# Stacked coordinates, 32x32 tiles in a recurrence, and fewer products on zeros in a group norm

## The chip, the cores and the metric

The kernel is written for one Trainium2 chip and runs on one of its cores. A core has five engines that work side by side, each through its own list of instructions in order: TensorE (PE; its weight loads are shown as PEld), VectorE (DVE), ScalarE (ACT), GpSimd (POOL) and SyncE (SP), which here only issues DMAs. They meet through semaphores. The metric is the device time of one execution in microseconds (us), and less is better.

## What is computed

The input is `x`, 16 images of 16x16 pixels with 32 channels, in fp32. Three stages, each added to its input:

```
x = x + deform(group_norm(x))          # 3x3 convolution to 64 channels gives two coordinates
                                       # per pixel and channel; bilinear samples of the channel
t = tokens(x)                          # 16 x 256 x 32
t = t + attention(layer_norm(t))       # softmax(n n^T / sqrt(32)) n, per image
t = t + rnn(layer_norm(t))             # y_s = sigmoid(batch_norm(W n)_s + V y_(s-1)), 256 steps
```

The group norm has 32 groups over 32 channels, so each channel of each image has its own mean and variance.

## The kernel before, in words

The order of the work on each engine is written out by hand, call by call, at the end of each engine's block (`@block.tensor` from line 854, `@block.vector` from line 1243, `@block.scalar` from line 515). A call waits on semaphores for its inputs and its buffers.

**Group norm.** The input comes in two halves `h`. For each: `group_sums` (VectorE) adds over a row, `means` (TensorE) adds over rows, `group_centre` (VectorE) subtracts, `group_squares` (ScalarE) squares, `group_square_sums` (VectorE) and `variances` (TensorE) add again, `group_inverse` (ScalarE, through logarithm and exponential) and `group_root` (VectorE) give the inverse deviation. Meanwhile `columns` (TensorE) transposes the centred pixels, and `normalise_columns(q)` (VectorE) writes them, scaled, as input of the convolution for quad `q` (four images; four quads). Between these calls TensorE runs `keep_clock`: products of a tile of zeros, whose results nobody reads.

**Convolution and coordinates.** `convolve(q, dy)` are three taps on TensorE, `coordinates(q)` and `clip_coordinates(q)` (VectorE) make both pixel coordinates of every channel, fp32, in `coord`: partitions 0 to 63 hold the first, 64 to 127 the second, for two channel halves of 32. `high_halves(q)` (ScalarE) rounds to fp16 in `high`, `low_halves(q)` (VectorE) puts what is left, as fp16, in `low`.

**Slots.** There are 16, four (`OCTS`) of each quad, each for eight channels. `spread_coords(slot, k)` (TensorE) copies coordinate `k` of the slot's channels to 16 partitions each, by products of a 0/1 matrix with `high` and then `low`, added up in PSUM; the slices have 32 partitions. `distances(slot, k)` (ScalarE) makes the distance from the partition's own row or column, and `negative_hats` and the first operand of `products` (VectorE) make of it the weights of the bilinear sample. `inner_sums(slot)` (TensorE) sums over one axis with the images, `products` multiplies with the other axis' weights, `outer_sums(slot)` sums these. `images(h)` (TensorE), `copy_images(h)` (ScalarE) and `diagonal_images(slot)` (GpSimd) lay the pixels out for it. Each of the two kinds of PSUM bank, for a spread `k` and for the inner sums, is there once. `add_samples(q)` closes the stage for a quad.

**Attention.** Per quad: layer norm (`centre`, `squares`, `variance`, `root`, `normalise`), `tokens`, `split_tokens`, `scores`, `exponentials`, `row_sums`, `attend` and on VectorE `reciprocals`, `scale_attention` and `add_residual`. The last turns the tokens into the order of the recurrence: position in the chunk, quad, chunk.

**Recurrence.** 256 steps are cut in 64 chunks of four, all chunks run side by side from a guess, and the pass is repeated four times with the end of the chunk before as start. So there are 14 steps, 13 of them with a product: `lay_inputs` (VectorE) writes the inputs in a bank, `recurrent` (TensorE) adds `V y`, a sigmoid (ScalarE) closes the step. Two chains, each of two quads, take turns. `project(q)` is the product with `W` ahead of it. `W` and `V` stand four times on the diagonal of a 128x128 matrix, zeros elsewhere.

**Constants.** GpSimd and VectorE make them at the start. `turn_sums` copies a tile of GpSimd's (`sum16`) to another order for `outer_sums`, `double_spread` doubles a part of the 0/1 matrix for the spreads, `centring` and `groups_of_partitions` make two small matrices.

Of the kernel before, what the change touches and what calls it, by code (L numbers as in the profile page):

```python
# [29 lines left out]
ALU = mybir.AluOpType  # L30
# [6 lines left out]
P = 128  # L37
# [13 lines left out]
def conv_attn_rnn_kernel(nc, x, conv_w, conv_b, ffn_w, ffn_v, gamma, beta, out):  # L51
# [10 lines left out]
    with ExitStack() as ctx:  # L62
# [60 lines left out]
        low = sb("low", [P, QUADS, QB * M], F16)  # L123

# [110 lines left out]
        spread_ready = [sem(f"spread_ready{k}") for k in range(2)]  # L235
        dist_done = [sem(f"dist_done{k}") for k in range(2)]
# [97 lines left out]
        def _(sp):  # L334
# [104 lines left out]
        def _(act):  # L439
# [79 lines left out]
            group_inverse(1)  # L519
            copy_columns(0)  # L520
            copy_columns(1)
            high_halves(0)
            copy_images(0)
            copy_weights()
            distances(0, 1)
            distances(0, 0)
            distances(1, 1)
            copy_images(1)
            distances(2, 1)
            high_halves(1)  # L530
            distances(1, 0)
            distances(3, 1)
            distances(2, 0)
            distances(4, 1)
            distances(3, 0)
            high_halves(2)
            distances(5, 1)
            distances(4, 0)
# [6 lines left out]
            squares(0, 0)  # L545
            distances(9, 1)
            distances(8, 0)
            root(0, 0)
            distances(9, 0)
            distances(10, 1)  # L550
            copy_tokens(0)
            high_halves(3)
            distances(11, 1)
            distances(10, 0)
            squares(0, 1)
            distances(12, 1)
            distances(11, 0)
            root(0, 1)
            distances(12, 0)
            distances(13, 1)  # L560
            distances(13, 0)
            copy_tokens(1)
            distances(14, 1)
            distances(14, 0)
            squares(0, 2)
            distances(15, 1)
# [3 lines left out]
            exponentials(0, 1)  # L570
            copy_tokens(2)
            exponentials(1, 0)
# [6 lines left out]
            copy_tokens(3)  # L579
            exponentials(3, 0)  # L580
            exponentials(3, 1)
            root(1, 0)
            squares(1, 1)
            squares(1, 2)
            root(1, 1)
# [36 lines left out]
        def _(pe):  # L622
# [90 lines left out]
            def spread_coords(slot, k):  # L713
# [141 lines left out]
            keep_clock(1)  # L855
            means(0)
            keep_clock(1)
# [3 lines left out]
            keep_clock(1)  # L861
            keep_clock(1)
            keep_clock(1)
            columns(0)
            means(1)
            keep_clock(1)
            keep_clock(1)
            keep_clock(1)
            keep_clock(1)
            variances(0)  # L870
            keep_clock(1)
            keep_clock(1)
            keep_clock(1)
            keep_clock(1)
            keep_clock(1)
            columns(1)
            token_columns(0)
            token_columns(1)
            variances(1)
# [4 lines left out]
            turn_weights()  # L884
            convolve(1, 1)
            images(0)
            convolve(1, 2)
            spread_coords(0, 1)
            spread_coords(0, 0)
            images(1)  # L890
            spread_coords(1, 1)
            inner_sums(0)
            spread_coords(1, 0)
# [559 lines left out]
```

## Time and profile before

| | us |
|---|---|
| median of 3 runs | 118.13 (118.08 to 118.18) |
| the profiled execution | 118.23 |
| its span, first to last instruction | 115.8 |
| busy: TensorE, VectorE, ScalarE, GpSimd | 104.8, 90.1, 74.1, 18.3 |

The span is shorter than the time by what lies around the program. A row of the timeline gives the start in us from the span's start, the length, the engine, the line of the kernel, the operation, its output and inputs, their shapes, how many instructions were put together (x), and in brackets the idle time before it and what ended it. A matmul of fp32 data appears as two instructions.

### The profile page before, as it was taken

What the parts mean: (1) busy time and instruction counts of PE and PEld (TensorE: products, weight loads), DVE (VectorE), ACT (ScalarE), POOL (GpSimd) and SP (SyncE); (2) the same over time, 40 slices, a digit from 0 to 9 for tenths busy, and PEclk for the clock granted to TensorE, in tenths of its full rate; (3) what the DMA queues carried; (4) which work ended last, traced back from release to release, by engine and by line L of the source; (5) the groups of instructions that cost most, each with busy time, mean ns of one, the idle gap of its engine ahead of it and who ended that gap; (6) DMA issues with size and microseconds to landing.
All of it is one profiled execution on the core that took longest, in us unless ns stands there. A gap on an engine that the chain in (4) does not pass through costs nothing.

```text
span 115.8 us, 3260 instructions
## 1 busy us (share of the span) xinstructions
PE 104.8 (90%) x1321; PEld 56.4 (49%) x1321; DVE 90.1 (78%) x190; ACT 74.1 (64%) x124; POOL 18.3 (16%) x47
## 2 busy tenths in 40 slices
PE   5999999999999999999999999999998779777950
PEld 2346764553343544434444354555664368555630
DVE  6339979638795895989799869499999997775663
ACT  4002650799689778899978796838854951666620
POOL 7885044479000000000000000000000001000000
PEclk9999999999999999999999999999999999999995
DMA  0456400000000000000000000000000000000044
GB/s 10 114 129 100 66 6 6 0 0 3 6 0 0 6 0 6 0 8 0 0 6 0 6 0 6 0 0 6 0 0 0 6 3 0 0 0 0 0 91 91
DMA packets 8181, 1.95 MB, mean 17 GB/s; under 512 B 7912, under 2 KB 7912, under 8 KB 8168
## 3 DMA queue, kind: packets, MB, share of 16 engines
q1 hardware_dynamic: 7640, 1.63, 6.9%
q8 instruction: 10, 0.16, 0.6%
q10 hardware_dynamic: 528, 0.13, 0.5%
q14 instruction: 3, 0.02, 0.1%
HBM read 1.23 MB, written 0.52 MB: 15 GB/s over the span
## 4 chain that ended last, share of the span: by engine, by line
issue 61%; PE 26%; ACT 6%; DVE 3%; POOL 3%; POOLq 1%; DVEq 0%
PE inner_bank L629 9%; PE pair_banks L1027 6%; PE sum_norm_banks L698 5%; POOL xb L427 3%; ACT ys L597 2%; ACT hats L487 2%; PE pair_banks L664 2%; PE inner_bank L1036 1%; ACT ends L597 1%; PE inner_bank L676 1%; PE inner_bank L654 1%; POOLq L62 1%; DVE pair_banks L1376 0%; PE pair_banks L708 0%; ACT xs L468 0%
## 5 line engine op out<-in xcount | busy, mean ns | idle before, releaser
L487 ACT ACTIVATE hats<-pair_banks,hat_mid 128x1024 f32<-128x1024 f32 x32 | 34.0, 1110 | 6.7 <-PE pair_banks L708 6.7
L1192 DVE SCALAR_TENSOR_TENSOR prod<-hats,inner_bank 128x512 f32<-128x512 f32 x32 | 20.7, 683 | 5.1 <-PE inner_bank L746 4.9
L746 PE MATMUL inner_bank<-hats,xb 32*32 32x256 f32 x512 | 17.5, 380 | 0.6 <-DVE prod L1192 0.5
L1184 DVE TENSOR_SCALAR hats<-hats 128x1024 f32<-128x1024 f32 x16 | 10.9, 689 | 3.2 <-ACT hats L487 3.2
L629 PE MATMUL inner_bank<-warm 128*128 128x512 f16 x35 | 11.1, 480 | 1.3 <-DVE warm L1070 1.3
L698 PE MATMUL sum_norm_banks<-xc,conv_wt 128*128 128x512 f32 x24 | 12.2, 618 | 0.0
L746 PEld LDWEIGHTS inner_bank<-hats,xb 32*32 32x32 f32 x512 | 7.8, 104 | 8.9 <-DVE prod L1192 4.8
L435 POOL TENSOR_TENSOR brstd<-bve,neg_half 128x1 f32<-128x1 f32 x1 | 0.6, 556 | 68.0 <-DVE bve L1363 68.0
L763 PE MATMUL sum_norm_banks<-prod,sum 128*32 128x256 f32 x128 | 9.8, 390 | 0.2 <-DVE prod L1192 0.2
L708 PE MATMUL pair_banks<-high,spread 32*128 32x256 f16 (+1 forms) x96 | 9.7, 310 | 0.0
L1376 DVE TENSOR_SCALAR pair_banks<-sum_norm_banks,gmv,bscale 128x256 f32<-128x256 f32 x13 | 7.1, 551 | 3.1 <-ACT ys L597 1.6
L1027 PE MATMUL pair_banks<-ys,wv_t 128*128 128x128 f32 x40 | 7.4, 307 | 1.9 <-ACT ys L597 1.4
L708 PE MATMUL pair_banks<-low,spread 32*128 32x256 f16 (+1 forms) x96 | 8.9, 303 | 0.0
L708 PEld LDWEIGHTS pair_banks<-high,spread 32*128 32x128 f16 x96 | 4.0, 91 | 8.1 <-issue 6.4
L597 ACT ACTIVATE ys<-pair_banks,gb 128x128 f32<-128x128 f32 x18 | 5.7, 366 | 2.9 <-PE pair_banks L1027 2.9
L1027 PEld LDWEIGHTS pair_banks<-ys,wv_t 128*128 128x128 f32 x40 | 5.5, 188 | 3.8 <-ACT ys L597 3.3
L451 ACT ACTIVATE sq<-xn 128x512 f32<-128x512 f32 x2 | 1.3, 630 | 9.4 <-DVE xn L1110 9.4
L629 PEld LDWEIGHTS inner_bank<-warm 128*128 128x128 f16 x35 | 4.0, 123 | 6.7 <-issue 3.9
L1227 DVE RECIPROCAL rden<-inner_bank 128x256 f32<-128x256 f32 x4 | 7.0, 1754 | 0.2
L427 POOL TENSOR_TENSOR xb<-xs,mask 128x128 f32<-128x128 f32 x16 | 6.5, 438 | 4.2 <-ACT xs L468 4.2
L698 PEld LDWEIGHTS sum_norm_banks<-xc,conv_wt 128*128 128x128 f32 x24 | 3.8, 189 | 3.7 <-issue 3.7
L763 PEld LDWEIGHTS sum_norm_banks<-prod,sum 128*32 128x32 f32 x128 | 2.6, 108 | 5.6 <-issue 3.6
(175 smaller groups left out, 174.8 us busy)
## 6 DMA issues: line engine op xcount, KB each, us to landing
xr<-in_x_dram SPq DMA_DIRECT2D x2, 256.0 KB
xt<-in_x_dram SPq DMA_DIRECT2D x8, 64.0 KB, 2.5
out_dram<-result SPq DMA_DIRECT2D x3, 128.0 KB, 2.1
wc<-in_L_conv_W_dram SPq DMA_DIRECT2D x2, 72.0 KB, 5.3
out_dram<-result ACTq DMA_DIRECT2D x1, 128.0 KB, 2.6
cb<-in_L_conv_b_dram SPq DMA_DIRECT2D x4, 0.1 KB, 2.8
w_nat<-in_L_ffn_W_dram SPq DMA_DIRECT2D x4, 4.0 KB, 1.7
v_nat<-in_L_ffn_V_dram SPq DMA_DIRECT2D x4, 4.0 KB, 1.6
```

The source lines that it names most:

```text
L427: pool.tensor_tensor(xb[:, slot, :, :, :], src, msk, ALU.mult).then_inc(xb_done, 1)
L487: act.activation(hats[:, slot % HBUF, k, :, :, :].rearrange("p h b m -> p (h b m)"), pair[1 - k][:, :], ACT.Abs, bias=hat_mid[:, 0:1]).the ...
L597: act.activation(states(k, s)[:, chain(c), :], pre(i if turn else 1, c).rearrange("p (q c) -> p q c", c=NCH), ACT.Sigmoid, bias=gb[:, 1:2] ...
L629: pe.matmul(G[1][:, :], warm[:, 0:P], warm[:, :], start=True, stop=True)
L698: ins = pe.matmul((RB if q == 0 else MA)[:, :], conv_wt[:, dy, :], xc[:, q * QB:(q + 1) * QB, dy:dy + HH, :].rearrange("p b r m -> p b (r ...
L708: return pe.matmul(pair[1 - k][:, half * 512 + i * n:half * 512 + (i + 1) * n], spread[rows, o, first:first + 8, :].rearrange("p c r -> p ...
L746: ins = pe.matmul(G[i][outs, :].rearrange("p (h b m) -> p h b m", h=2, b=2)[:, :, half, :], xb[rows, slot, j, :, :].rearrange("p c r -> p ...
L763: ins = pe.matmul(RB[j * C:(j + 1) * C, 0:T].rearrange("p (h m) -> p h m", h=2), sum16[:, j // 2, o, :], prod[:, slot % 2, j // 2, :, j % ...
L1027: return pe.matmul(dst, wv_t[:, 1, :], src, start=False, stop=True, skip_group_check=True)
L1184: dve.tensor_scalar(h, h, 1.0, 0.0, ALU.subtract, ALU.min).then_inc(hat_done, 1)
L1192: dve.scalar_tensor_tensor(out=prod[:, slot % 2, i].rearrange("p h b m -> p h (b m)"), in0=hats[:, slot % HBUF, 0, :, 2 * i:2 * i + 2, :]. ...
L1376: dve.tensor_scalar(dst.rearrange("p g (q c) -> p g q c", c=NCH), step_inputs(s).rearrange("p (g q) c -> p g q c", g=CHAINS), gmv[:, 0:1], ...
```

## The change

It has five parts.

1. SyncE copies `high` and `low` of quads 1 to 3 by DMA into a tile `stack`, in which each 64 partitions hold the high and the low part of one channel half, for each coordinate. `spread_coords` of slots 4 to 15 then takes one product with 64 rows in place of two with 32 rows. Slots 0 to 3 stay as they were.
2. `recurrent` and `project` take four products of 32x32, one for each copy on the diagonal, in place of one of 128x128.
3. Of the seventeen single `keep_clock` calls in the group norm four stay; the eighteen at the start stay.
4. `scale_attention` writes its result in the order of the recurrence, and `add_residual` reads it straight.
5. The orders of TensorE, VectorE and ScalarE are others. On VectorE `turn_sums` and `double_spread` stand first.

```diff
+        stack = sb("stack", [P, 2, QUADS, QB * M], F16)
...
+            for q in range(1, QUADS):
+                for part in range(2):
+                    sp.wait_ge((high_done, low_done)[part], q + 1)
+                    for k in (1, 0):
+                        for half in range(2):
+                            to, at = (2 * half + part) * C, (2 * k + half) * C
+                            sp.dma_start(stack[to:to + C, k, q, :], (high, low)[part][at:at + C, q, :]).then_inc(stacked[k][q], 16)
             sp.wait_ge(result_done, OUT_HALF)
...
-                if slot % OCTS == 0:
-                    pe.wait_ge(low_done, q + 1)
+                o = slot % OCTS
+                if slot == 0:
+                    pe.wait_ge(low_done, 1)
+                elif slot % OCTS == 0:
+                    pe.wait_ge(stacked[k][q], 4 * 16)
+                n = QB * M // (2 - k)
                 for i in range(2 - k):
-                    for part in range(2):
+                    if q == 0:
+                        for part in range(2):
+                            for half in range(2):
+                                ins = spread_part(slot, k, part, half, i, n)
+                    else:
+                        first = 4 * i if k == 0 else 0
                         for half in range(2):
-                            ins = spread_part(slot, k, part, half, i, QB * M // (2 - k))
+                            rows = slice(2 * half * C, 2 * (half + 1) * C)
+                            ins = pe.matmul(pair[1 - k][:, half * 512 + i * n:half * 512 + (i + 1) * n],
+                                            spread[rows, o, first:first + 8, :].rearrange("p c r -> p (c r)"),
+                                            stack[rows, k, q, i * n:(i + 1) * n], start=True, stop=True,
+                                            skip_group_check=True)
...
-                pe.matmul(projected(q).rearrange("p (s c) -> p s c", s=CHUNK), wv_t[:, 0, :], n2s[:, :, q, :],
-                          start=True, stop=True).then_inc(wx_ready, 1)
+                for j in range(QB):
+                    r = slice(j * C, (j + 1) * C)
+                    ins = pe.matmul(projected(q)[r, :].rearrange("p (s c) -> p s c", s=CHUNK), wv_t[r, 0, r], n2s[r, :, q, :],
+                                    start=True, stop=True, skip_group_check=True)
+                ins.then_inc(wx_ready, 1)
...
-                return pe.matmul(dst, wv_t[:, 1, :], src, start=False, stop=True, skip_group_check=True)
+                for j in range(QB):
+                    r = slice(j * C, (j + 1) * C)
+                    ins = pe.matmul(dst[r], wv_t[r, 1, r], src[r], start=False, stop=True, skip_group_check=True)
+                return ins
...
-                dve.tensor_tensor(attn[:, q, :], G[0][:, 0:T], rden[:, q, :], ALU.mult).then_inc(attn_scaled, 1)
+                dve.tensor_tensor(attn[:, q, :].rearrange("p (s c) -> p c s", s=CHUNK), G[0][:, 0:T].rearrange("p (c s) -> p c s", s=CHUNK),
+                                  rden[:, q, :].rearrange("p (c s) -> p c s", s=CHUNK), ALU.mult).then_inc(attn_scaled, 1)
...
-                by_step = (t[:, q, :].rearrange("p (c s) -> p s c", s=CHUNK) for t in (attn, t1))
-                dve.tensor_tensor(t2[:, :, q, :], *by_step, ALU.add).then_inc(t_done[1], 1)
+                dve.tensor_tensor(t2[:, :, q, :], attn[:, q, :].rearrange("p (s c) -> p s c", s=CHUNK),
+                                  t1[:, q, :].rearrange("p (c s) -> p s c", s=CHUNK), ALU.add).then_inc(t_done[1], 1)
```

The new orders up to the sixth slot, several calls to a line. TensorE, behind the first eighteen fills:

```
means(0); columns(0); means(1); variances(0); columns(1); keep_clock(1) x4
token_columns(0); variances(1); token_columns(1); convolve(0, 0); convolve(0, 1); convolve(0, 2)
convolve(1, 0); images(0); convolve(1, 1); convolve(1, 2); spread_coords(0, 1); turn_weights()
images(1); spread_coords(1, 1); spread_coords(0, 0); convolve(2, 0); inner_sums(0)
spread_coords(2, 1); spread_coords(1, 0); convolve(2, 1); convolve(2, 2); inner_sums(1)
spread_coords(2, 0); spread_coords(3, 1); outer_sums(0); outer_sums(1); inner_sums(2)
spread_coords(4, 1); spread_coords(3, 0); convolve(3, 0); convolve(3, 1); spread_coords(4, 0)
spread_coords(5, 1); inner_sums(3); convolve(3, 2); spread_coords(6, 1); spread_coords(5, 0)
outer_sums(2); inner_sums(4); spread_coords(7, 1); spread_coords(6, 0); outer_sums(3); inner_sums(5)
```

VectorE:

```
turn_sums(); double_spread(); group_sums(0); group_centre(0); group_sums(1); group_square_sums(0)
group_centre(1); grid_points(); group_square_sums(1); group_root(0); normalise_columns(0)
normalise_columns(1); group_root(1); coordinates(0); normalise_columns(2); clip_coordinates(0)
low_halves(0); coordinates(1); clip_coordinates(1); normalise_columns(3); negative_hats(0)
negative_hats(1); products(0, 0); products(0, 1); centring(); low_halves(1); negative_hats(2)
products(1, 0); products(1, 1); coordinates(2); products(2, 0); clip_coordinates(2)
```

ScalarE:

```
group_squares(0); group_squares(1); group_inverse(0); sort_weights(); copy_columns(0); copy_columns(1)
group_inverse(1); high_halves(0); copy_images(0); distances(0, 1); copy_weights(); copy_images(1)
distances(1, 1); distances(0, 0); high_halves(1); distances(2, 1); distances(1, 0); distances(2, 0)
distances(3, 1); distances(4, 1); distances(3, 0); high_halves(2); distances(4, 0); distances(5, 1)
```

Later, `split_tokens(1)` and `(2)` come sooner, `groups_of_partitions` comes ahead of the fourth reciprocals, and `low_halves(3)` and `high_halves(3)` come earlier.

## Rows read from the trace of the kernel before

**Rows 1.** Chain that ended last, front: start us, us, what ran.

```profile
8.45 0.14 PE sum_norm_banks L638 x2
...
15.57 3.64 PE sum_norm_banks L698 x8
...
22.04 0.56 PE pair_banks L708 x6
```

**Rows 2.** Timeline, VectorE and GpSimd, front: start us, us, what [idle before].

```profile
6.73 1.05 DVE L1106 TENSOR_REDUCE gn_sum<-xr 128x32 f32<-128x512 f32 x1 [2.62 <-DMA xr<-in_x_dram]
...
7.65 0.32 POOL L401 TENSOR_SCALAR_AFFINE_SELECT sum<-sum 128x128 f32<-128x128 f32 x1
...
8.63 0.69 DVE L1110 TENSOR_TENSOR xn<-xr,sum_norm_banks 128x512 f32<-128x512 f32 x1 [0.86 <-PE sum_norm_banks L638]
...
11.45 0.68 DVE L1110 TENSOR_TENSOR xn<-xr,sum_norm_banks 128x512 f32<-128x512 f32 x1
...
14.49 0.69 DVE L1163 TENSOR_TENSOR xc<-pair_banks,gn_rstd 128x512 f32<-128x512 f32 x1
```

**Rows 3.** Timeline, one slot in mid-run: inner sums, then products.

```profile
44.94 1.09 PE L746 MATMUL inner_bank<-hats,xb 32*32 32x256 f32 x32
...
46.08 1.28 DVE L1192 SCALAR_TENSOR_TENSOR prod<-hats,inner_bank 128x512 f32<-128x512 f32 x2 [1.30 <-PE inner_bank L746]
```

**Rows 4.** Instructions of line 746: ns min/median/max, first and last start.

```profile
L746 PE MATMUL inner_bank<-hats,xb x512: 374/374/398, 24.5 to 70.4; 32*32 32x256 f32 x171
```

**Rows 5.** Windows: length, busy us PE, PEld, DVE, ACT, POOL, clock, DMA.

```profile
42.00:70.00 28.00, 27.37 (x553) 12.71 (x560) 24.17 (x46) 24.49 (x34) 0.00 (x0) 1.00 0.01 3
```

**Rows 6.** Page's costliest groups, ScalarE: busy, mean ns, idle before it.

```profile
L487 ACT ACTIVATE hats<-pair_banks,hat_mid 128x1024 f32<-128x1024 f32 x32 | 34.0, 1110 | 6.7 <-PE pair_banks L708 6.7
```

**Rows 7.** Chain of work that ended last, one step of the recurrence.

```profile
99.61 0.50 PE pair_banks L1027 x2
...
100.14 0.38 ACT ys L597
```

**Rows 8.** Timeline, the two copies that move, and GpSimd beside one.

```profile
14.61 1.29 POOL L418 TENSOR_TENSOR xcs<-xn,gn_rstd 128x512 f32<-128x512 f32 x1 [3.77 <-DVE gn_rstd L1154]
...
15.10 0.88 DVE L1128 COPY spread<-spread 128x256 f16<-128x256 f16 x1
...
26.50 0.66 DVE L1134 COPY sum<-sum 64x128 f32<-64x128 f32 x2
```

**Rows 9.** Timeline, TensorE: spreads as pair and alone, and what follows.

```profile
40.39 0.39 PE L708 MATMUL pair_banks<-high,spread 32*128 32x512 f16 x4
...
41.00 1.13 PE L698 MATMUL sum_norm_banks<-xc,conv_wt 128*128 128x512 f32 x2
...
42.05 1.09 PE L746 MATMUL inner_bank<-hats,xb 32*32 32x256 f32 x32
...
58.09 0.28 PE L708 MATMUL pair_banks<-high,spread 32*128 32x256 f16 x2
...
58.63 1.09 PE L746 MATMUL inner_bank<-hats,xb 32*32 32x256 f32 x32
```

**Rows 10.** Timeline, SyncE's queue: one of sixteen small loads.

```profile
14.62 0.42 SPq L353 DMA_DIRECT2D w_nat<-in_L_ffn_W_dram  x1
```

**Rows 11.** DMA issues: size of each, median us from issue to landing.

```profile
w_nat<-in_L_ffn_W_dram SPq DMA_DIRECT2D x4, 4.0 KB, 1.7
```

**Rows 12.** Groups by line, VectorE, attention: busy us, mean ns, idle before.

```profile
L1237 DVE TENSOR_TENSOR t<-attn,t 128x256 f32<-128x256 f32 x4 | 2.6, 656 | 0.1
...
L1232 DVE TENSOR_TENSOR attn<-inner_bank,rden 128x256 f32<-128x256 f32 x4 | 1.7, 424 | 0.1
```

**Rows 13.** Timeline, TensorE: eight instructions on four tiles of 128x32.

```profile
12.06 0.25 PE L645 MATMUL sum_norm_banks<-block,gn_sq 128*32 128x8 f32 x8
```

**Rows 14.** Busy time by window, the run's end.

```profile
109.60:113.00 3.40, 1.93 (x12) 1.17 (x11) 2.40 (x7) 1.25 (x4) 0.00 (x0) 1.00 0.36 77
...
113.00:115.80 2.80, 0.19 (x2) 0.09 (x2) 0.92 (x3) 0.00 (x0) 0.00 (x0) 0.50 0.42 94
```

More of the change, by code:

```diff
@@ L235, in conv_attn_rnn_kernel @@
         spread_ready = [sem(f"spread_ready{k}") for k in range(2)]
+        stacked = [[sem(f"stacked{k}_{q}") for q in range(QUADS)] for k in range(2)]
         dist_done = [sem(f"dist_done{k}") for k in range(2)]
@@ L850, in project @@
                 pe.wait_ge(ln_done[1], q + 1)
[L851 to L852 removed]
+                for j in range(QB):
[3 more added lines that the diff above has]
+                ins.then_inc(wx_ready, 1)
             keep_clock(WARM - 4)
[L855 removed]
             means(0)
+            columns(0)
+            means(1)
+            variances(0)
+            columns(1)
             keep_clock(1)
@@ L860, in _ @@
             keep_clock(1)
[L861 to L876, printed above, removed]
             token_columns(0)
+            variances(1)
             token_columns(1)
-            variances(1)
             convolve(0, 0)
@@ L917, in _ @@
             spread_coords(6, 0)
-            convolve(3, 2)
+            outer_sums(3)
             inner_sums(5)
@@ L1241, in statistics @@
                 dve.bn_stats(bst[:, f, :], S[:, f * 512:(f + 1) * 512]).then_inc(wx_stats, 1)
+            turn_sums()
+            double_spread()
             group_sums(0)
@@ L1251, in _ @@
             normalise_columns(0)
-            double_spread()
+            normalise_columns(1)
             group_root(1)
-            centring()
-            normalise_columns(1)
+            coordinates(0)
             normalise_columns(2)
-            normalise_columns(3)
-            coordinates(0)
             clip_coordinates(0)
@@ L1262, in _ @@
             clip_coordinates(1)
+            normalise_columns(3)
             negative_hats(0)
             negative_hats(1)
-            turn_sums()
             products(0, 0)
             products(0, 1)
+            centring()
+            low_halves(1)
+            negative_hats(2)
             products(1, 0)
-            low_halves(1)
             products(1, 1)
-            negative_hats(2)
+            coordinates(2)
+            products(2, 0)
+            clip_coordinates(2)
             negative_hats(3)
-            coordinates(2)
-            clip_coordinates(2)
-            products(2, 0)
+            negative_hats(4)
             products(2, 1)
             products(3, 0)
-            negative_hats(4)
+            low_halves(2)
             products(3, 1)
+            coordinates(3)
             negative_hats(5)
-            add_samples(0)
-            low_halves(2)
             products(4, 0)
@@ L1285, in _ @@
             negative_hats(6)
-            coordinates(3)
-            negative_hats(7)
+            add_samples(0)
             products(5, 0)
             products(5, 1)
+            clip_coordinates(3)
+            negative_hats(7)
+            negative_hats(8)
             products(6, 0)
             products(6, 1)
-            negative_hats(8)
-            clip_coordinates(3)
+            low_halves(3)
             negative_hats(9)
@@ L1340, in _ @@
             add_residual(2)
+            groups_of_partitions()
             reciprocals(3)
```

96 lines of the change are left out of this document (47 added, 49 removed).

## The prediction

> **What bounds the kernel now.** I read the chain of work that ended last first, then the timeline by stage, then busy time by window. The chain splits the run in three.
>
> Up to 22 us TensorE is on the chain in one queue: fills (products on zeros), transposes, sums, eight instructions of convolution from 15.57, and the first spread of coordinates at 22.04 [rows 1]. Under that queue lies a second chain, input DMA to VectorE to group statistics: the first sum starts when half the input lands at 6.73, the first centring at 8.63, the second half's at 11.45, the first normalised columns at 14.49 [rows 2].
>
> From 24 to 72 us sixteen slots run one after another: inner sums on TensorE, two products on VectorE, and again inner sums, since both use one pair of banks. One turn takes at least 46.08 - 44.94 + 1.28, so about 2.45 us [rows 3]; the sixteen came 3 apart on average, (70.4 - 24.5)/15.3 [rows 4]. In 42 to 70 us TensorE is busy 27.4 of 28, ScalarE 24.5, VectorE 24.2 [rows 5]: three engines near their limits, so a saving on one returns a part of itself. ScalarE's halves of a hat, 1.1 each, waited 6.7 us for spreads in the whole run [rows 6].
>
> From 98 us the recurrence is a pure latency chain: TensorE 0.50, ScalarE 0.38, and two hand-overs of 0.03, 0.94 together, thirteen times [rows 7].
>
> **Part 1: the front.** VectorE now begins with `turn_sums` and `double_spread`, ahead of `group_sums(0)`. `turn_sums` waits for the third write of the tile by GpSimd, which ends at 7.65 + 0.32 = 7.97 [rows 2]; the input is there at 6.73. GpSimd's list is unchanged, and VectorE takes its list in order, so everything behind it waits. The two copies took 0.66 together; the spread copy took 0.88 when it ran, and that one ended at 15.98, just behind a GpSimd operation that ended at 15.90 [rows 8]. I read this as waiting for GpSimd and bound the copy between 0.33 (one of the 64x128 copies) and 0.88; 0.6, since in the new place GpSimd's operations are short (0.32). So `group_sums(0)` starts at about 9.2 instead of 6.73: +2.5, bounds 2.2 and 2.8.
>
> Of that, some comes back. The sum was ready at 7.78, but `means(0)` ran at 8.45, behind fills [rows 1], and the centring came 0.85 after the sum; with the fills gone I take 0.45 (the weights and the product still have to run): -0.4. The second half's data no longer has to be waited for. Adding VectorE's row durations in order, 9.2 + 1.05 + 0.45 + 0.69 + 1.06 + 1.02, less some 0.2 of overlap, puts the second centring at 13.25 against 11.45, +1.8. From there to the first normalised columns the list is the same: 16.3, and the convolution can start at 17.05 against 15.57, +1.5, since before it had to wait for the queue, not for its data. `turn_weights` (0.22) has moved behind, so the first spread comes at about 23.1 against 22.04, +1.1. `double_spread` (0.88) and `centring` also no longer stand between the columns, which hides in TensorE's queue.
>
> **Part 2: the first slots.** Here I walked the three lists of the new order with row durations: 0.9 for a convolution tap [rows 1], 1.1 for a pair of hats' half on ScalarE [rows 6], 1.05 for inner sums and 1.28 for products [rows 3]. TensorE: spread(0,1) 23.1, weights, then `images(1)` at 24.05 (it waits for the second coordinates, 23.3 + 0.7), spread(1,1) and spread(0,0) to 25.7, `convolve(2,0)` to 26.6, and only then `inner_sums(0)`, two later than before (24.5). ScalarE: hats (0,1) to 24.8, two copies to 25.7, (1,1) to 26.8, (0,0) to 27.8. So the first products start at 27.9 against 27.2, when `turn_sums` (0.66) still stood in front of them: +0.7. TensorE then does two more taps, and inner sums 1 start at 30.1, 2 at 33.1 (before 32.9), 3 at 37.3 (35.55), since two taps of quad 3 and the wait for hats (3,0), 36.8, stand ahead of it, 4 at 40.5 (39.4) and 5 at 43.0 (42.05 [rows 9]), with all convolutions finished. I carry +1.0; bounds 0 (the copy is short, and the queue closes up) and +1.8 (the lateness of slot 3 stays).
>
> **Part 3: stacked coordinates, slots 4 to 15.** Half as many products per slot (12 to 6). The gain is smaller than half: before, the two coordinates' spreads used different rows of the array and ran side by side; a pair issued together held TensorE from 40.39 to 41.00, 0.61, for twelve instructions [rows 9]. Stacked, each coordinate takes all the rows and the two run one after the other; two streams of 0.21 remain, as before, plus the same 0.2 of hand-over, so 0.54: -0.07. A lone spread of the first coordinate held it 58.63 - 58.09 = 0.54 [rows 9] and drops two of its four turns of 0.11: -0.22. And ScalarE gets its tile 0.2 sooner where it waits. Between 0.07 and 0.22 for each of ten late slots I take 0.12, nearer the pair, as most are pairs: -1.2, bounds 0 (side by side anyway) and -2.2.
>
> The 24 DMAs cost SyncE 0.42 each, and one of the nearest kind lands 1.7 after its issue [rows 10, 11]. Four issues and a landing are 3.4 us behind `low_halves`. In my walk, quad 1's low halves are ready at 30.1, spread(4,1) wants its rows at 34.2 and its share lands at 32.8; the later quads have more. So they cost nothing; without that cover it would be up to 3.4 a quad. SyncE's queue has nothing else until the store at 110.
>
> **Part 4: attention.** `scale_attention` now scatters its output and `add_residual` reads one operand out of order instead of two. The add took 656 ns with two such reads, the multiply 424 with none [rows 12]. The row supports 0.1 saved on the add; no row shows a scattered write, so the multiply pays between 0 and 0.23. Three of four quads are hidden behind the next row sums; the last is on the path. I take +0.1 and -0.1: 0, bounds -0.23 and +0.13. By the Trainium skill, "SBUF — State Buffer" (section "Door 1: The DMA port swizzle", its note on lines), an access that leaves its 16-byte line pays; by that rule the scattered write pays about what the add saves, so the sum would be the same 0 at best. `groups_of_partitions` (0.16) fits before the fourth reciprocal.
>
> **Part 5: the recurrence.** A 128x128 product with its weights took 0.50 on the chain. For four 32x32 tiles of 128 columns there is no row. One bound: 32 instructions on eight 32x32 tiles with 256 columns, four turns of each tile, took 1.09, and one instruction 0.374 [rows 3, 4]: (1.09 - 0.374)/3 = 0.24 a turn, 0.12 at half the columns; two turns are 0.12 + (0.374 - 0.12) = 0.37, with the issue of the tiles 0.02 to 0.05 more, so 0.40. The other: eight instructions on four column tiles, two turns of 8 columns, took 0.25 [rows 13]; 120 more columns add 0.11 a turn: 0.47. I take 0.43, nearer the first, whose tiles have the same shape: 0.07 saved, thirteen times, -0.9; bounds -0.4 and -1.3. VectorE lays the step's inputs (0.55) once the second chain's state of the step before is out; at a step of 0.87 that is ready just ahead of the product, and it would bind below 0.85. `project(3)` gives 0.05.
>
> **Sum.** The profiled execution has a span of 115.8 and took 118.23, the three runs a median of 118.13; the 2.4 around the span stay. +1.0 - 1.2 + 0 - 0.9 - 0.05 = -1.15: 117.1.
>
> **Rivals.**
> *TensorE's clock falls in the group norm.* Thirteen of seventeen fills go, and TensorE stands idle from the end of the first fills at 8.45 to past 10. The granted clock was 1.00 (2.4 GHz) in 42 to 70 us [rows 5] and still in 109.6 to 113.0, where TensorE was busy 1.93 of 3.40; behind that it fell to 1.2 GHz [rows 14]. The new group norm looks no busier. If it falls while transposes, fills and sums (about 2.9 us of work ahead of the convolution) run, they take twice as long, and some 1.6 reaches the convolution: 118.6, slower. It decides from a loss of 1.4. Against it: four fills are left, and transposes keep coming. The Trainium skill, "TensorE: Matmul & The Clock Gate" (section "HAM oscillation"), says idle gaps between bursts send the engine back to the lower clock; by that rule this rival would be the likeliest, at 118.6.
> *Stacking returns nothing*, as the spreads already ran side by side and the other engines close the gap: 117.1 + 1.2 = 118.3, no change.
> *The slots tighten more*: slot 5 is level instead of late: 116.1. For it: ScalarE's 6.7 us of waits for spreads, and all convolutions done early.
> *The clock falls in the recurrence*, as only four of the array's sixteen tiles work: two passes double, +0.25 in each of thirteen steps: about 120.5. Against it: slots with small tiles kept 2.4 GHz.
>
> **Chances.** Forecast 0.42, clock in the front 0.22, stacking returns nothing 0.15, tighter slots 0.14, clock in the recurrence 0.07. Under 0.2% (0.24 us) is about what cannot be told from no change. Faster: 0.38 + 0.14 + 0.04 + 0.04 = 0.60; the same 0.12; slower 0.28. The range from 115.6 to 118.9 holds the first four without their tails; the likeliest one's own is 116.2 to 117.9.
>
> **What would show it.** `group_sums(0)` near 9.2; the convolution near 17; `inner_sums(5)` near 43; late slots at 2.65 apart; recurrence steps of 0.87 instead of 0.945; the granted clock 2.4 GHz from 8 to 113. Wrong if the clock row shows 1.2 in the front, if the pairs of spreads still hold TensorE 0.61, or if ScalarE then waits for a stacked tile's DMA.

## The result and the profile after

The changed kernel took 121.81 us (median of 4 runs, 120.85 to 122.41) against 118.16 (118.08 to 118.21): ratio 1.030, 95% interval 1.023 to 1.037. It is slower, where the prediction said 117.1. The runs of the changed kernel differ by their mean granted clock, 0.974 in the fastest and 0.959 to 0.964 in the others; the profiled execution is the fastest, with a span of 118.4.

The page's row of TensorE and of its granted clock, in forty slices of the span of the changed kernel:

```profile
PE   5963899999998999999999999999999769776850
PEclk9999769999999999999999999999999999999995
```

TensorE's third to fifth slice are now 6, 3 and 8, and right behind the 3 the clock goes to 7 and 6. By windows (length; busy us of PE, PEld, DVE, ACT, POOL; clock; DMA share; GB/s):

```profile
8.00:13.20 5.20, 1.99 (x14) 1.61 (x14) 4.58 (x8) 0.63 (x1) 2.17 (x8) 1.00 0.62 106
13.20:16.60 3.40, 3.40 (x21) 2.55 (x22) 3.20 (x9) 1.74 (x5) 0.56 (x1) 0.50 0.07 9
```

TensorE worked 1.99 of 5.20 us at 2.4 GHz; then the granted clock was 1.2 GHz for 3.4 us in which it was busy throughout. The same two windows of the kernel before were all work at full clock:

```profile
8.00:13.20 5.20, 5.20 (x41) 3.40 (x39) 4.25 (x7) 1.63 (x4) 2.13 (x8) 1.00 0.62 106
13.20:16.60 3.40, 3.40 (x31) 2.79 (x30) 2.72 (x7) 1.58 (x7) 1.29 (x1) 1.00 0.06 9
```

The timeline of VectorE in the front of the changed kernel answers to [rows 2, 8]:

```profile
7.98 0.57 DVE L1149 COPY sum<-sum 64x128 f32<-64x128 f32 x2 [3.88 <-POOL sum L410]
8.58 0.35 DVE L1143 COPY spread<-spread 128x256 f16<-128x256 f16 x1
8.84 1.00 DVE L1121 TENSOR_REDUCE gn_sum<-xr 128x32 f32<-128x512 f32 x1
10.40 0.69 DVE L1125 TENSOR_TENSOR xn<-xr,sum_norm_banks 128x512 f32<-128x512 f32 x1 [0.56 <-PE sum_norm_banks L647]
...
12.91 0.67 DVE L1125 TENSOR_TENSOR xn<-xr,sum_norm_banks 128x512 f32<-128x512 f32 x1
```

VectorE stood for 3.88 us until GpSimd's write, made its two copies, and began the first sum at 8.84 instead of 6.73. The second centring came at 12.91 instead of 11.45. TensorE behind it, answering to [rows 1]:

```profile
9.98 0.38 PE L647 MATMUL sum_norm_banks<-gn_sum,block 128*128 128x32 f32 x2 [2.14 <-DVE gn_sum L1121]
...
13.69 1.97 PE L673 MATMUL pair_banks<-ident,xn 128*128 128x128 f32 x8
15.45 1.62 PE L638 MATMUL inner_bank<-warm 128*128 128x512 f16 x4
...
18.25 3.60 PE L707 MATMUL sum_norm_banks<-xc,conv_wt 128*128 128x512 f32 x8
...
24.39 0.39 PE L717 MATMUL pair_banks<-high,spread 32*128 32x512 f16 x2
```

TensorE stood for 2.14 us until the first sum was there. After the clock had fallen, eight transposes took 1.97 us and four fills 1.62; the convolution starts at 18.25 where the same view of the kernel before has 15.50, the first spread at 24.39 for 21.97. The first spread of stacked coordinates waited for its DMA, and ScalarE for the spread:

```profile
29.71 2.66 SPq L367 DMA_DIRECT2D stack<-high  x4
32.41 3.50 SPq L367 DMA_DIRECT2D stack<-low  x4
...
36.40 0.39 PE L745 MATMUL pair_banks<-stack,spread 64*128 64x512 f16 x2 [0.51 <-DMA stack<-low]
...
36.83 1.11 ACT L496 ACTIVATE hats<-pair_banks,hat_mid 128x1024 f32<-128x1024 f32 x1 [1.27 <-PE pair_banks L745]
```

After that a pair of stacked spreads holds TensorE 46.95 - 46.41 = 0.54. In the kernel before it was 0.61 in [rows 9], but 46.52 - 45.97 = 0.55 for another pair, whose first row and whose successor are these:

```profile
45.97 0.39 PE L708 MATMUL pair_banks<-high,spread 32*128 32x512 f16 x4
...
46.52 0.70 PE L788 MATMUL sum_norm_banks<-ln_root,block 128*128 128x256 f32 x2
```

The stacked pair and its successor:

```profile
46.41 0.61 PE L745 MATMUL pair_banks<-stack,spread 64*128 64x512 f16 x6
46.95 0.63 PE L785 MATMUL sum_norm_banks<-prod,sum 128*32 128x256 f32 x6
```

The sixteen inner sums ran from 28.3 us where [rows 4] have 24.5. The attention's two lines on VectorE, for [rows 12]; the scaling went from 424 to 615 ns, the add from 656 to 637:

```profile
L1252 DVE TENSOR_TENSOR t<-attn,t 128x256 f32<-128x256 f32 x4 | 2.5, 637 | 0.1
L1247 DVE TENSOR_TENSOR attn<-inner_bank,rden 128x256 f32<-128x256 f32 x4 | 2.5, 615 | 0.3 <-PE inner_bank L857 0.2
```

And two steps of the recurrence in the chain that ended last, for [rows 7]:

```profile
102.77 0.38 ACT ys L606
103.14 0.08 issue
103.22 0.46 PE pair_banks L1041 x8
...
103.70 0.38 ACT ys L606
104.07 0.05 issue
104.12 0.46 PE pair_banks L1041 x8
...
104.61 0.38 ACT ys L606
```

TensorE's part fell from 0.50 to 0.46, the step from 0.945 to 0.92.

### The profile page after: what moved, and what is told of

Its sections match the earlier page's. It is cut to its first block, busy times and chain, and to the rows that moved or that the text cites. A ratio compares the mean times of both kernels' runs of the same rounds, so it can differ in the third digit from the quotient of the medians.

```text
span 118.4 us, 3474 instructions
## 1 busy us (share of the span) xinstructions
PE 102.6 (87%) x1416; PEld 50.8 (43%) x1416; DVE 90.0 (76%) x190; ACT 74.6 (63%) x124; POOL 18.8 (16%) x47
## 3 DMA queue, kind: packets, MB, share of 16 engines
q1 hardware_dynamic: 8792, 2.41, 9.2%
## 4 chain that ended last, share of the span: by engine, by line
issue 61%; PE 14%; POOL 11%; DVE 7%; ACT 4%; POOLq 1%; DVEq 0%
POOL xb L436 6%; PE pair_banks L1041 5%; POOL spread L403 3%; ACT ys L606 2%; PE sum_norm_banks L707 2%; PE pair_banks L673 2%; DVE gn_sum L1121 2%; PE inner_bank L1051 1%; PE inner_bank L638 1%; ACT ends L606 1%; PE inner_bank L663 1%; DVE gn_sq L1130 1%; DVE xn L1125 1%; DVE xc L1178 1%; PE sum_norm_banks L652 1%
## 5 line engine op out<-in xcount | busy, mean ns | idle before, releaser
L707 PE MATMUL sum_norm_banks<-xc,conv_wt 128*128 128x512 f32 x24 | 11.7, 609 | 0.2 <-ACT xs L477 0.2
L638 PE MATMUL inner_bank<-warm 128*128 128x512 f16 x22 | 8.2, 549 | 1.3 <-DVE warm L1085 1.3
L745 PE MATMUL pair_banks<-stack,spread 64*128 64x256 f16 (+1 forms) x72 | 8.1, 310 | 0.6 <-DMA stack<-low 0.5
L1041 PE MATMUL pair_banks<-ys,wv_t 32*32 32x128 f32 x160 | 6.5, 275 | 2.3 <-ACT ys L606 1.8
L745 PEld LDWEIGHTS pair_banks<-stack,spread 64*128 64x128 f16 x72 | 2.6, 94 | 8.0 <-issue 4.2
L1041 PEld LDWEIGHTS pair_banks<-ys,wv_t 32*32 32x32 f32 x160 | 3.4, 103 | 5.2 <-ACT ys L606 4.0
L638 PEld LDWEIGHTS inner_bank<-warm 128*128 128x128 f16 x22 | 2.9, 136 | 5.6 <-issue 3.9
L830 PE MATMUL pair_banks<-n_hl 32*128 32x256 f16 x96 | 4.8, 269 | 0.0
```

The source lines that it names most:

```text
L638: pe.matmul(G[1][:, :], warm[:, 0:P], warm[:, :], start=True, stop=True)
L707: ins = pe.matmul((RB if q == 0 else MA)[:, :], conv_wt[:, dy, :], xc[:, q * QB:(q + 1) * QB, dy:dy + HH, :].rearrange("p b r m -> p b (r ...
L745: ins = pe.matmul(pair[1 - k][:, half * 512 + i * n:half * 512 + (i + 1) * n], spread[rows, o, first:first + 8, :].rearrange("p c r -> p ( ...
L1041: ins = pe.matmul(dst[r], wv_t[r, 1, r], src[r], start=False, stop=True, skip_group_check=True)
```

## The experiments

All ran against the kernel before, which stayed between 118.00 and 118.58 us in all of its runs beside them, with a clock of at least 0.987. Where a kernel's clock fell in some of its runs, those runs are given one by one, since they are what is studied; a ratio is then that of the runs that kept the clock. "Fills" are the products on zeros.

**e1_fills_back.** On TensorE, with the four behind `columns(1)` kept:

```
+ keep_clock(1)
  means(0)
+ keep_clock(1) x7
  columns(0); means(1)
+ keep_clock(1) x4
  variances(0)
+ keep_clock(1) x5
  columns(1)
```

> The kernel after the change with the 17 products on zeros put back between the steps of the group norm; nothing else is touched, turn_sums and double_spread stay first on VectorE. Theory C (clock): without the fills the granted clock fell to 1.2 GHz from 13.2 to 16.6 us, which by the rows cost about 1.6 us in the profiled run (columns(1) took 1.97 us and four fills took 1.62 us at the low clock) and more in the runs with a mean clock of 0.96. With the fills it stays at 2.4 GHz up to the end of the attention: first convolution at about 16.7 us instead of 18.25, and a time near 119.3 us instead of 121.8. Theory V (VectorE's order): the loss is the first sum, at 8.84 instead of 6.73 us; the fills return nothing, the time stays at 121 us or above, because PE then does the fills ahead of columns(1).

Measured: 120.22, 120.25 and 120.32 us at a clock of 0.989 to 0.992, 121.83 and 122.11 at 0.974 and 0.975; ratio of the former 1.017 (1.015 to 1.019). The fills alone don't hold the clock once the first sum is late, and at a full clock 2 us of loss stay. Neither theory alone fits: both causes are there.

**e2_vector_back.**

```
- turn_sums(); double_spread()      (ahead of group_sums(0))
  normalise_columns(0)
+ double_spread()
  ...
+ turn_sums()
  products(0, 0)
```

> The kernel after the change with turn_sums and double_spread put back to where they were on VectorE (turn_sums ahead of the first product, double_spread behind the first normalised columns); the fills stay out. Theory C: the first sum comes at 6.7 us and the steps behind it about 2 us sooner, so PE idles a little less, but the clock still falls within the group norm; time 119 to 120.5 us, mean clock still below 0.98. Theory V: the sum is the whole loss of the front; the first convolution comes at 16 us and the time is 118.0 to 118.6 us, with the clock where it may be.

Measured: 117.32 and 117.66 us at a clock of 1.000 and 0.989, 119.89 and 120.42 at 0.976 and 0.967. Without fills the clock falls in some executions and not in others; where it holds, this kernel is faster than the one before.

**e3_both_back.** Both edits above.

> The kernel after the change with both put back: the 17 fills, and VectorE's old order in the group norm. What is left of the change is the stacking by DMA, the 32x32 tiles, the scattered scaling and the new order of the spreads and products. If theories C and V together are the cause, the front is that of the kernel before (first convolution at about 15.6 us) and the gains that the trace shows stand alone: slots 5 to 15 shorter by 0.9 us, the recurrence by 0.25 us, the scaling longer by 0.3 us: 117.2 us. Rival S: the wait of the spread of slot 4 for its stacked rows and the new order cost as much as they return; then 118.2 us or above.

Measured: 118.74 us (118.41 to 118.88), clock at least 0.987 in all six runs; ratio 1.0042 (1.0028 to 1.0056). The clock holds, but 0.5 us of loss is left, on the side of rival S.

**e4_before_no_fills.** The kernel before with the edit of the first experiment reversed, four fills behind `columns(1)`.

> The kernel before the change with the 17 fills taken out of the group norm and four put behind columns(1), as the change does; all else as before. Theory C: the granted clock falls to 1.2 GHz somewhere between 9 and 17 us, the first convolution comes 1 to 2 us later than 15.57 us, and the time is 119.2 to 120.5 us. Theory V: the clock does not fall, or its fall costs nothing because VectorE sets the group norm; 118.0 to 118.3 us.

Measured in twelve runs: five at 117.84 to 118.14 (clock 0.988 to 1.000; ratio 0.9981, 0.9969 to 0.9994), two at 119.64 and 119.73 (0.974, 0.978), five at 120.87 to 121.17 (0.964 to 0.966). The fills' absence alone does it, with VectorE's order untouched. Its profile is of an execution of 121.17:

```profile
8.00:11.50 3.50, 1.85 (x12) 1.45 (x12) 2.55 (x4) 0.63 (x1) 2.10 (x8) 1.00 0.56 104
11.50:18.40 6.90, 6.64 (x41) 5.38 (x41) 4.43 (x10) 1.73 (x5) 1.27 (x1) 0.51 0.23 33
```

Idle at full clock, then 6.9 us of work at half speed, about 3 us lost. Where the clock holds, the fills cost about 0.2 us (118.18 - 117.98, the medians).

**e5_before_vector_first.** The kernel before with the second edit reversed.

> The kernel before the change with turn_sums and double_spread alone put first on VectorE; the 17 fills stay. Theory V: the first sum starts at about 8.8 us instead of 6.73 and that is carried to the end, less what the two copies cost where they stood (0.6 to 0.9 us there, in part beside waits): 119.3 to 120.2 us at a full clock. Rival: the group norm has room, since VectorE also waits for PE and ScalarE there, and the later sum is caught up by the fourth inner sums: 118.1 to 118.6 us.

Measured: 119.73 and 119.76 us at a clock of 0.988 and 0.990, 121.43 and 121.45 at 0.976; ratio of the former two 1.013 (119.75/118.26). The late sum is not caught up: 1.5 us reach the end. It also leaves TensorE idle until the late sum, and the clock falls in half of the runs, 17 fills or not; that the idle time is the reason is argued here and tested in e12_more_fills.

**e6_before_tiles.** In the kernel before:

```
- return pe.matmul(dst, wv_t[:, 1, :], src, ...)
+ for j in range(QB):
+     r = slice(j * C, (j + 1) * C)
+     ins = pe.matmul(dst[r], wv_t[r, 1, r], src[r], ...)
+ return ins
```

and the same in `project`.

> The kernel before the change with the 32x32 diagonal tiles alone, in the recurrence and in the projection. Theory T: as the trace of the changed kernel shows it, a step takes 0.92 instead of 0.945 us, 13 steps or 0.3 us in all, so 117.8 to 117.9 us. The prediction on record had 0.9 us (117.25). Rival: four small products instead of one cost PE's queue as much as the shorter product saves: 118.1 to 118.2 us.

Measured: 118.22 against 118.26, ratio 0.9997 (0.9987 to 1.0006). No gain that can be measured.

**e7_before_stacked.** The kernel before, with the new `spread_coords`, the tile `stack` and SyncE's 24 DMAs of the change.

> The kernel before the change with the stacked coordinates alone (the DMAs into stack and one product in place of two from the fifth slot), in the old order of the instructions. Theory G (gain): the spreads of slots 4 to 15 release PE earlier, worth 0.9 us as between the slots 5 and 15 of the changed kernel, and the spread of slot 4 waits for its rows by less than that: 117.2 to 117.8 us. Rival W (wait): the rows of slot 4 land some 4 us after low_done, as in the changed kernel, where PE waited 0.5 us and ScalarE 1.3 us for them; the old order has less other work to put there, and the wait eats the gain: 118.1 to 119.0 us.

Measured: 124.30 to 126.49 us, +7.7 in the median. The direction is rival W's; its size is far beyond it. In the old order the last quad's low halves come late. SyncE, TensorE and the window behind, in this kernel:

```profile
58.22 2.49 SPq L367 DMA_DIRECT2D stack<-low  x4
```

```profile
60.82 1.04 PE L745 MATMUL pair_banks<-stack,spread 64*128 64x512 f16 x6 [4.15 <-DMA stack<-low]
```

```profile
60.00:67.00 7.00, 6.18 (x68) 2.24 (x76) 2.94 (x6) 3.93 (x6) 0.00 (x0) 0.51 0.05 14
```

TensorE waits 4.15 us for four issues and a landing, and the next 7 us run at 1.2 GHz. All waits for these rows are 5.8 us together; the run of 124.30 us, with a mean clock of 0.986, lost 6.0. So the DMAs are hidden only in an order that brings the coordinates forward.

**e8_before_scattered.** In the kernel before:

```
- dve.tensor_tensor(attn[:, q, :], G[0][:, 0:T], rden[:, q, :], ALU.mult)
+ dve.tensor_tensor(attn[:, q, :].rearrange("p (s c) -> p c s", s=CHUNK), G[0][:, 0:T].rearrange("p (c s) -> p c s", s=CHUNK),
+                   rden[:, q, :].rearrange("p (c s) -> p c s", s=CHUNK), ALU.mult)
```

and `add_residual` reading `attn` in the order of the steps.

> The kernel before the change with the scaling of the attention writing in the order of the steps (strided) and the residual's sum reading it plainly, alone. Theory: the scaling takes 0.615 instead of 0.424 us and the sum 0.637 instead of 0.656; two or three of the four are on the path of the attention, so 0.2 to 0.5 us later: 118.4 to 118.7 us. The prediction on record had nothing (118.1 to 118.2), with VectorE's gaps between the reciprocals and the scaling as the cover.

Measured: 118.50, ratio 1.0019 (1.0009 to 1.0028), about 0.24 us lost, in the theory's range.

```profile
L1237 DVE TENSOR_TENSOR t<-attn,t 128x256 f32<-128x256 f32 x4 | 2.6, 652 | 0.1
L1232 DVE TENSOR_TENSOR attn<-inner_bank,rden 128x256 f32<-128x256 f32 x4 | 2.5, 614 | 0.1
```

The scattered write costs 190 ns an instruction, the read put straight returns 4.

**e9_no_extra_fills.** As e3_both_back, without the four fills behind `columns(1)`.

> The kernel after the change with VectorE's old order in the group norm and exactly the 17 fills of the kernel before, without the four that the change has behind columns(1). The run with both put back and these four kept took 118.74 us at a full clock; four fills are 0.86 us at that clock and stood ahead of the second variances. Theory: they were most of what was left of the loss, and stacking, tiles and order now show their gain: first convolution at 15.5 us, 117.7 to 118.0 us, faster than before the change by 0.2 to 0.4%. Rival: PE has room behind columns(1), the four cost nothing, and the loss of 0.5 us lies in the new order of the slots: 118.5 to 118.8 us.

Measured: 117.94, ratio 0.9979 (0.9966 to 0.9991). The four fills were the loss of e3_both_back; the rival falls.

**e10_plain_scaling.** The same, with the edit of e8_before_scattered reversed.

> As the kernel without the four extra fills, and with the scaling of the attention and the residual's sum as before the change as well; of the change there remain the stacking by DMA, the tiles and the order of the slots. Theory: the scattered scaling costs 0.24 us here too, as it did in the kernel before: 117.4 to 117.75 us, the fastest kernel with a steady clock. Rival: with the later reciprocals of this order the scaling lies beside other work, and the time equals that of the kernel without the four extra fills.

Measured: 117.51, ratio 0.9934 (0.9916 to 0.9951): faster than both kernels.

**e11_unstacked.** As e9_no_extra_fills, with the old `spread_coords` and without the DMAs.

> As the kernel without the four extra fills, with the plain spreads of high and low halves put back and the DMAs into stack taken out, in the new order of all engines. This takes the stacking apart from the order. Theory G: the order alone gives nothing and the stacked spreads are worth 0.9 us from slot 5 on, less the wait of slot 4: this kernel takes 0.5 to 1.0 us more than the stacked one, so 118.3 to 118.9 us. Rival O: the order is what gains, the stacking pays for its own wait and no more: this kernel takes the same time as the stacked one or less, 117.4 to 117.9 us.

Measured: 119.48, ratio 1.0097 (1.0083 to 1.0112), 1.5 us more than the stacked kernel. Stacking is worth more than either theory gave it; rival O falls.

**e12_more_fills.** The changed kernel with the 17 fills and ten more ahead of `means(0)`, without the four.

> The kernel after the change, turn_sums and double_spread still first on VectorE, with the 17 fills back in their places, ten more ahead of the first means and the four behind columns(1) taken out. Theory: the clock fell in some runs of the kernels with VectorE's new order and 17 fills because PE stood idle for the 2 us by which the first sum came late; ten fills of 0.21 us cover that, so every run keeps 2.4 GHz and the price of the order stands alone: 119.2 to 119.6 us with little spread. Rival: the falls have nothing to do with that idle time; some runs still show 121 us and more, at a mean clock below 0.98.

Measured: 119.34 (119.32 to 119.57), ratio 1.0096 (1.0081 to 1.0111), clock at least 0.990 in all four runs:

```profile
8.00:13.20 5.20, 4.91 (x30) 2.79 (x29) 4.58 (x8) 0.63 (x1) 2.10 (x8) 1.00 0.64 108
13.20:16.60 3.40, 3.40 (x32) 2.65 (x30) 3.21 (x9) 1.77 (x5) 0.50 (x1) 1.00 0.07 9
```

With TensorE kept at work for 4.91 of 5.20 us the fall is gone, as the theory has it, and the price of VectorE's order stands alone.

**e13_no_tiles.** As e10_plain_scaling, with the edit of e6_before_tiles reversed.

> The kernel with plain scaling (stacking, tiles and new order of the slots; old group norm; 117.51 us) with the full 128x128 products put back in the recurrence and the projection. Theory Z: the tiles are worth nothing in time, as in the kernel before, where they changed 118.26 to 118.22; this kernel takes 117.4 to 117.6 us. Rival T: the shorter step seen in the traces (0.92 instead of 0.945 us, thirteen times) counts here: 117.7 to 117.9 us.

Measured: 117.44, ratio 0.9928 (0.9913 to 0.9944), against 0.9934 with the tiles. Theory Z. The chain that ended last shows where part of a shorter step goes, first without tiles, then with them, in the steps of the last pass that also turn a finished step out:

```profile
107.82 0.75 PE pair_banks L1049 x4
108.57 0.22 PE inner_bank L1058 x2
108.79 0.73 PE pair_banks L1049 x4
```

```profile
107.39 0.64 PE pair_banks L1054 x16
108.03 0.37 PE inner_bank L1064 x2
108.40 0.57 PE pair_banks L1054 x16
```

There the transposes of the output take 0.37 instead of 0.22 behind the tiles. From the first sigmoid to the last state the trace still has 0.2 us less with tiles. The medians of the two kernels don't show it, and in the kernel before the interval of e6_before_tiles leaves at most 0.15 us; where it goes is open.

**e14_turn_sums_first.** As e10_plain_scaling, with `turn_sums()` alone moved ahead of `group_sums(0)`.

> The kernel with plain scaling, with turn_sums alone put first on VectorE; double_spread stays behind the first normalised columns. Theory P: the delay is turn_sums, which waits for GpSimd's third write at 7.97 us and takes 0.57; the first sum comes at 8.5 us instead of 6.7, and nearly all of the 1.4 us remains: 118.5 to 119.0 us, in some runs more by a fall of the clock. Rival D: double_spread carries a good part, since it stands ahead of the first sum too; then 117.8 to 118.3 us.

Measured: 118.87, ratio 1.0056 (1.0040 to 1.0072), 1.36 us more than without the move. The delay is nearly all `turn_sums`; theory P.

```profile
7.99 0.57 DVE L1162 COPY sum<-sum 64x128 f32<-64x128 f32 x2 [3.89 <-POOL sum L410]
8.59 1.02 DVE L1134 TENSOR_REDUCE gn_sum<-xr 128x32 f32<-128x512 f32 x1
```

**e15_order_alone.** The kernel before with the new order of TensorE, VectorE and ScalarE behind the group norm, and nothing else.

> The kernel before the change with the new order of the instructions on TensorE, VectorE and ScalarE from the group norm's end on, and nothing else: plain spreads, full products in the recurrence, plain scaling, the 17 fills and VectorE's old group norm. Theory: the order is made for stacked spreads and costs 0.8 to 1.1 us without them: 119.0 to 119.4 us. Rival: it costs nothing, and the 119.48 us of the unstacked kernel came from tiles and scattered scaling: 118.1 to 118.6 us.

Measured: 118.98, ratio 1.0063 (1.0050 to 1.0076), just under the theory's range. Its sixteen inner sums, and those of e13_no_tiles, which differs by the stacking:

```profile
L748 PE MATMUL inner_bank<-hats,xb x512: 374/374/398, 25.6 to 71.2; 32*32 32x256 f32 x171
```

```profile
L768 PE MATMUL inner_bank<-hats,xb x512: 371/374/400, 25.9 to 70.1; 32*32 32x256 f32 x171
```

The order issues the first inner sums 1.1 us later than [rows 4] and then takes 71.2 - 25.6 = 45.6; with stacking they take 70.1 - 25.9 = 44.2. The products behind them, first in the kernel before, then with the new order:

```profile
L1192 DVE SCALAR_TENSOR_TENSOR prod<-hats,inner_bank x32: 680/681/689, 27.2 to 72.1; 128x512 f32<-128x512 f32 x32
```

```profile
L1194 DVE SCALAR_TENSOR_TENSOR prod<-hats,inner_bank x32: 680/684/690, 27.2 to 72.9; 128x512 f32<-128x512 f32 x32
```

The first product starts at 27.2 in both, the last 0.8 later: the order loses its time within the slots, not ahead of them. What stacking returns lies for the most part in the five turns from the tenth slot to the fifteenth, 0.97 us shorter than in this run. There spreads stand by themselves, not in pairs. Stacked, such a spread, of a first coordinate, and its successor are:

```profile
57.55 0.39 PE L745 MATMUL pair_banks<-stack,spread 64*128 64x256 f16 x4
57.87 0.70 PE L810 MATMUL sum_norm_banks<-ln_root,block 128*128 128x256 f32 x2
```

It holds TensorE 57.87 - 57.55 = 0.32 where [rows 9] have 0.54; a pair holds it 0.55 to 0.59 in this order and 0.53 to 0.54 stacked, where no wait falls in it.

## Why the prediction was wrong

The experiments form a ladder from one kernel to the other, each rung one edit (medians; the clock holds in all but the last):

| kernel | us | rung | forecast (bounds) |
|---|---|---|---|
| before | 118.21 | | |
| + new order (e15) | 118.98 | +0.77 | part of the front: +1.0 (0 to +1.8) |
| + stacking (e13) | 117.44 | -1.54 | -1.2 (-2.2 to 0) |
| + tiles (e10) | 117.51 | +0.07 | -0.9 (-1.3 to -0.4), projection -0.05 |
| + scattered scaling (e9) | 117.94 | +0.43 | 0 (-0.23 to +0.13) |
| + copies first on VectorE (e12, ten fills to cover) | 119.34 | +1.40 | rest of the front's +1.0 |
| fills out, four behind `columns(1)` | 121.81 | +2.47 | 0; rival: +1.5 |

- **The forecast went to the wrong case.** The step that failed is "Against it: four fills are left, and transposes keep coming", which left the fall of the clock a chance of 0.22. Those four fills stand behind the gap, and ran in the slow stretch themselves. Its mechanism is shown: e4 has it without the rest of the change, e12 removes it by work alone. It doesn't fall in every execution of a kernel without fills (e2, e4), but it did in all four of the changed one. The rival's price was about right for one such stretch: 119.7 against 118.0 us in e4. Most executions had more of it, as the clocks of 0.959 to 0.964 tell. The Trainium skill, "TensorE: Matmul & The Clock Gate" (section "HAM oscillation"), tells of idle gaps between bursts of work that send the engine back to the lower clock. The trace agrees, with 1.99 us of work in 5.20 ahead of the fall to 1.2 GHz, the longest gap being 2.14, and so the rule that spoke against the change deserved more than 0.22.
- **The clock is only half of the miss.** With fills that hold the clock the changed kernel still took 119.34 (e12), 2.2 above the forecast. The ladder against the sum: clock 2.47 (with what the fills themselves cost or save in it), the front 2.17 for 1.0, tiles and projection +0.07 for -0.95, scaling 0.43 for 0, stacking -1.54 for -1.2.
- **Part 1** had its mechanism right: `turn_sums` waited for GpSimd's third write, until 7.98 for 7.97 forecast. The sum came at 8.84 instead of 9.2: the spread copy delays it by 0.25 (8.59 without it in e14), less than the lower bound of 0.33. What reaches the end is 1.40 (1.5 in e5).
- **Part 2** was mis-sized: order and VectorE's copies together cost 0.77 + 1.40 = 2.17, beyond the upper bound of 1.8. With the clock held (e12) the convolution starts at 17.33 for the 17.05 of the walk, the first inner sums at 27.35 for 26.6, the sixth slot's at 43.90 for 43.0, which is 1.85 behind the kernel before and not 0.95:

```profile
17.33 3.60 PE L707 MATMUL sum_norm_banks<-xc,conv_wt 128*128 128x512 f32 x8
...
27.35 1.09 PE L768 MATMUL inner_bank<-hats,xb 32*32 32x256 f32 x32
...
43.90 1.10 PE L768 MATMUL inner_bank<-hats,xb 32*32 32x256 f32 x32
```

- **Part 3**: the size is -1.54 for -1.2, within the bounds, but the pair's 0.54 agrees by luck: the forecast's own terms, 2 x 0.21 + 0.2, add to 0.62, and pairs before held TensorE 0.55 as well as 0.61, so on a pair almost nothing is gained. The -0.22 of a lone spread is borne out, and there the gain lies (e15). The late slots came 2.67 apart in e13, for 2.65 forecast. That the DMAs cost nothing is wrong at slot 4: an issue took 0.67 to 0.88 us (2.66/4 and 3.50/4), not 0.42, and behind the wait of 0.51 on TensorE ScalarE stood for 1.27. It holds from there on, but only because the new order brings the coordinates forward (e7).
- **Part 4** failed: the scattered write costs 0.19 an instruction, inside its own bounds of 0 to 0.23, but the -0.1 for the add is not there (656 to 637 or 652 ns), and the time rose by 0.24 (e8) to 0.43. In the traces of e9 and e10 the last scaling starts at the same 87.87, and what stands behind it comes 0.19 later; the profiled executions differ by 0.23. The intervals of e9 and e10 are wide enough for 0.24, so that the price is larger here than in e8 is not shown. The Trainium skill, "SBUF — State Buffer" (section "Door 1: The DMA port swizzle"), charges each access that crosses to a new line; the multiply agrees, 424 to 614 ns with a strided write. But one strided operand of the add costs as much as two, so no balance of writes against reads follows from it.
- **Part 5** failed in its sum: TensorE's part was 0.46 for a forecast of 0.43, but the hand-over to it took 0.05 and 0.08 where it takes 0.04 without tiles, the step came to 0.92 instead of 0.87, the steps with output gave a part back, and no time was left to measure.
- e10, with the clock held and VectorE's old order in the front, took 117.51 us. That this is near 117.1 is luck: it is 0.70 below the kernel before, where Parts 3 and 5 had 2.15, and the copies' share of the forecast's +1.0 is not in it.

## What to carry to other kernels

Products on zeros that only hold the clock can cost time on the critical path and save more than they cost: before taking them out, look at how busy TensorE is without them, and look at several executions, since a kernel may keep its clock in one and lose it in the next. A short setup copy at the head of an engine's list costs the wait for its own input, not its duration. An order, a wait and a transfer that were made for each other must be judged together: stacking alone cost 7.7 us, the order alone 0.8, both together gained 0.8.

## What the runs showed of the hardware

- A copy's price depends on what runs beside it: the same copy of `spread` on VectorE took 0.35 us in the changed kernel and 0.50 in e12 beside GpSimd's operations of 0.2 to 0.3 us, and 0.88 beside GpSimd's product of two tensors [rows 8]. The Trainium skill, "SBUF — State Buffer" (section "SBUF: two separate sides"), has some instructions of VectorE take turns with GpSimd's at a shared pair of ports, each for its whole length; the end of the slow copy just behind GpSimd's agrees with it.
- Issues of small SBUF-to-SBUF DMAs on SyncE took 0.60 to 0.88 us each (2.41/4 to 3.50/4), against 0.42 for loads of the weights [rows 10].
- Products of 32 rows in different rows of the array overlapped: a pair of spreads, twelve products, held TensorE 0.55 us, and one coordinate's eight alone 0.54 (kernel before). Joined to 64 rows, the pair took 0.54 and the lone spread 0.32 (e13).
